# Routing by two words: token and gap are sent to the routed place, u is stored once in order

### Which function is being tuned?

```python
h = _layernorm(x, ln_g, ln_b).reshape(Tn, D)
top_vals, top_idx = jax.lax.top_k(h @ Wr, 2)            # 7 routed experts
gates = jax.nn.softmax(top_vals, axis=-1)
...
pos = jnp.sum(jnp.cumsum(onehot, axis=0) * onehot, axis=-1) - 1
keep = pos < CAPACITY                                   # 732 of 2048 * 2 * 1.25 / 7
xe = zeros.at[idx, pos_c].set(h[tok], mode='drop')
ye = einsum(silu(einsum(xe, W1)) * einsum(xe, W3), W2)
out = zeros.at[tok].add(ye[...] * gate) + silu(h @ W1s) * (h @ W3s) @ W2s
```

### Which lines change?

The table has two words a row, and only token and gap are sent there. It is cleared by one DMA. Each group's u is stored once, in order, in a tensor of its own, whose spare rows are zeroed. For a chunk GpSimd first gathers the two words of each slot (`ids`), then with the tokens as indices the rows of u (`gather`); the words lie in two sets, so those of the next expert can be gathered early. A last call of `ids` for an expert that does not exist reads row 0 of the table.

```diff
-    sent_d = nc.dram_tensor("sent_scratch", (SENT_ROWS + 2 * GT * 2 * P, UW), F32, kind="Internal").ap()
+    sent_d = nc.dram_tensor("sent_scratch", (SENT_ROWS + 2 * GT * 2 * P, 2), F32, kind="Internal").ap()
+    u_d = nc.dram_tensor("u_scratch", (T + SPARE * P, D), F32, kind="Internal").ap()
...
-        for k, at in enumerate((21, 23, 24, 31, 42, 46, 50, 54)):
+        for k, at in enumerate((24, 31, 42, 46)):
             put(0, -BEFORE, k, [("clear", at)])
...
             def next_res(b, q):
                 if q < 2:
                     load_res(b, q + 2)
+                sp.wait_ge(u_ok, OPEN + b * GB + (q + 1))
+                sp.sem_inc(sp_go, 1)
+                sp.dma_start(u_t[b * GB + q], u[q][:, :, 0:D]).then_inc(u_out[q], 16)
...
-                sp.dma_start(sent_t[:, k * CLEAR:(k + 1) * CLEAR, :],
-                             blank.rearrange("p (a w) -> p a w", a=1).broadcast_to([P, CLEAR, SPARE * UW])
-                             ).then_inc(none_in[k % 2], 16)
+                if k == 0:
+                    sp.dma_start(sent_t, blank).then_inc(none_in[0], 16)
+                else:
+                    sp.dma_start(u_spare[k - 1], zrow[:, :]).then_inc(none_in[k % 2], 16)
...
                         pool.indirect_dma_start(sent_d, bass.IndirectOffsetOnAxis(ap=sendto[:, q, t, c:c + 1], axis=0),
-                                                u[q][:, t, :], None).then_inc(sent[q], 16)
+                                                u[q][:, t, TOK:TOK + 2], None).then_inc(sent[q], 16)
...
+            def ids(e, part, par):
+                if not (isinstance(e, int) and e == 0):
+                    pool.wait_ge(ids_in[part], e * (16 * HALF))
+                pool.sem_inc(pool_go, 1)
+                v.tensor_copy(gcur[:, part, :], gidx[:, bass.ds(e * ST + part * HALF, HALF)]).then_inc(g_cur, 1)
+                pool.wait_ge(g_cur, e * 2 + (part + 1))
+                if not (isinstance(e, int) and e < 2):
+                    pool.wait_ge(e_dst, e * 2 + part - 3)
+                    pool.wait_ge(e_exp, e * 2 + part - 3)
+                pool.sem_inc(pool_go, 1)
+                for t in range(HALF):
+                    w = LASTW if part * HALF + t == ST - 1 else P
+                    pool.indirect_dma_start(sent_of(par, part)[0:w, t, :], None, sent_d,
+                                            bass.IndirectOffsetOnAxis(ap=gcur[0:w, part, t:t + 1], axis=0)
+                                            ).then_inc(ids_in[part], 16)
+
-            def gather(e, part):
+            def gather(e, part, par):
+                pool.wait_ge(ids_in[part], e * (16 * HALF) + 16 * HALF)
                 if not (isinstance(e, int) and e == 0):
                     pool.wait_ge(gathered[part], e * (16 * HALF))
                 pool.sem_inc(pool_go, 1)
-                v.tensor_copy(gcur[:, part, :], gidx[:, bass.ds(e * ST + part * HALF, HALF)]).then_inc(g_cur, 1)
-                pool.wait_ge(g_cur, e * 2 + (part + 1))
+                v.tensor_copy(gsrc[:, part, :], sent_of(par, part)[:, :, 0]).then_inc(g_src, 1)
+                pool.wait_ge(g_src, e * 2 + (part + 1))
...
                     w = LASTW if part * HALF + t == ST - 1 else P
-                    pool.indirect_dma_start(rows[0:w, part, t, :], None, sent_d,
-                                            bass.IndirectOffsetOnAxis(ap=gcur[0:w, part, t:t + 1], axis=0)
+                    pool.indirect_dma_start(rows[0:w, part, t, 0:D], None, u_d,
+                                            bass.IndirectOffsetOnAxis(ap=gsrc[0:w, part, t:t + 1], axis=0)
                                             ).then_inc(gathered[part], 16)
...
-            gather(0, 0)
-            gather(0, 1)
+            ids(0, 0, 0)
+            ids(0, 1, 0)
+            gather(0, 0, 0)
+            ids(1, 0, 1)
+            gather(0, 1, 0)
+            ids(1, 1, 1)
...
             def during(e, par):
                 release(e, 0)
-                gather(e + 1, 0)
+                gather(e + 1, 0, 1 - par)
                 scatter(e - 1, 1, 1 - par)
-                gather(e + 1, 1)
+                gather(e + 1, 1, 1 - par)
                 exps(e + 1, 0, 1 - par)
                 release(e, 1)
                 scatter(e, 0, par)
                 exps(e + 1, 1, 1 - par)
+                ids(e + 2, 0, par)
+                ids(e + 2, 1, par)
```

More of the change, by code:

```diff
@@ L72, in sandwich_kernel @@
     SPARE = 3
-    CLEAR = 4
     SENT_ROWS = 32 * SPARE * P
@@ L82, in sandwich_kernel @@
     x2_d = nc.dram_tensor("x2_scratch", (T, D), F32, kind="Internal").ap()
-    sent_d = nc.dram_tensor("sent_scratch", (SENT_ROWS + 2 * GT * 2 * P, UW), F32, kind="Internal").ap()
-    sent_t = sent_d[0:SENT_ROWS, :].rearrange("(r p k) w -> p r (k w)", p=P, k=SPARE)
+    sent_d = nc.dram_tensor("sent_scratch", (SENT_ROWS + 2 * GT * 2 * P, 2), F32, kind="Internal").ap()
+    sent_t = sent_d[0:SENT_ROWS, :].rearrange("(p r) w -> p (r w)", p=P)
+    u_d = nc.dram_tensor("u_scratch", (T + SPARE * P, D), F32, kind="Internal").ap()
+    u_t = u_d[0:T, :].rearrange("(g t p) d -> g p t d", p=P, t=GT)
+    u_spare = u_d[T:T + SPARE * P, :].rearrange("(k p) d -> k p d", p=P)
     y_d = nc.dram_tensor("y_scratch", (T + SPARE * P, D), F32, kind="Internal").ap()
@@ L207, in sandwich_kernel @@
         m_lo = sb("m_lo", [P, KC, D], F32R)
-        blank = early[:, 0:SPARE * UW]
+        blank = early[:, 0:2 * (SENT_ROWS // P)]
         lg = sb("lg", [P, 2 * GT, E])
@@ L222, in sandwich_kernel @@
         moved = sb("moved", [P, E, ST])
-        gidx = sb("gidx", [P, E * ST], U32)
+        gidx = sb("gidx", [P, (E + 1) * ST], U32)
         gcur = sb("gcur", [P, 2, HALF], U32)
+        gsrc = sb("gsrc", [P, 2, HALF], U32)
+        sent_of = lambda par, part: rows[:, part, HALF, par * 2 * HALF:(par + 1) * 2 * HALF].rearrange("p (t w) -> p t w", w=2)
         scur = sb("scur", [P, 2, 2, HALF], U32)
@@ L304, in sandwich_kernel @@
         gathered = [sem(f"gathered{i}") for i in range(2)]
+        ids_in = [sem(f"ids_in{i}") for i in range(2)]
+        g_src = sem("g_src")
+        u_out = [sem(f"u_out{i}") for i in range(GB)]
         added = [sem(f"added{i}") for i in range(2)]
@@ L332, in sandwich_kernel @@
         t_out = [sem(f"t_out{i}") for i in range(TX)]
-        NCONST = 21
+        NCONST = 22
         H_LOADS = 16 * (GB - 1)
@@ L493, in attend @@
                     steps[name](b, q)
-        CLEARS = 32 // CLEAR
+        CLEARS = 1 + SPARE
         block = ctx.enter_context(nc.Block())
@@ L673, in _ @@
             sp.wait_ge(ht_ps, OPEN + 2 * 2 * E)
+            for k in range(2):
+                sp.wait_ge(ids_in[k], 16 * HALF * (E + 1))
             for k in range(TX):
@@ L725, in _ @@
             made(v.memset(blank, 0.0), True)
-            made(v.iota(blank.rearrange("p (k w) -> p k w", w=UW)[:, :, TOK], [[1, SPARE]], base=T, channel_multiplier=SPARE,
+            made(v.memset(gidx[:, E * ST:(E + 1) * ST], 0))
+            made(v.iota(blank.rearrange("p (r k w) -> p r k w", k=SPARE, w=2)[:, :, :, 0], [[0, SENT_ROWS // (P * SPARE)], [1, SPARE]],
+                        base=T, channel_multiplier=SPARE,
                         allow_small_or_imprecise_dtypes=True))
@@ L779, in gather @@
                 pool.sem_inc(pool_go, 1)
-                v.tensor_copy(gcur[:, part, :], gidx[:, bass.ds(e * ST + part * HALF, HALF)]).then_inc(g_cur, 1)
-                pool.wait_ge(g_cur, e * 2 + (part + 1))
+                v.tensor_copy(gsrc[:, part, :], sent_of(par, part)[:, :, 0]).then_inc(g_src, 1)
+                pool.wait_ge(g_src, e * 2 + (part + 1))
                 if not (isinstance(e, int) and e == 0):
[L783 to L789, removed]
+                    pool.wait_ge(ht_ps, OPEN + e * 4 + part * 2 - 2)
                 pool.sem_inc(pool_go, 1)
@@ L792, in gather @@
                     w = LASTW if part * HALF + t == ST - 1 else P
-                    pool.indirect_dma_start(rows[0:w, part, t, :], None, sent_d,
-                                            bass.IndirectOffsetOnAxis(ap=gcur[0:w, part, t:t + 1], axis=0)
+                    pool.indirect_dma_start(rows[0:w, part, t, 0:D], None, u_d,
+                                            bass.IndirectOffsetOnAxis(ap=gsrc[0:w, part, t:t + 1], axis=0)
                                             ).then_inc(gathered[part], 16)
             def exps(e, part, par):
-                pool.wait_ge(gathered[part], e * (16 * HALF) + 16 * HALF)
+                pool.wait_ge(ids_in[part], e * (16 * HALF) + 16 * HALF)
                 if not (isinstance(e, int) and e < 2):
                     pool.wait_ge(e_gate, e * 2 + part - 3)
-                v.tensor_tensor(exd[:, par, part, :], ebase[:, :], rows[:, part, 0:HALF, GAP],
+                v.tensor_tensor(exd[:, par, part, :], ebase[:, :], sent_of(par, part)[:, :, 1],
                                 ALU.pow).then_inc(e_exp, 1)
@@ L828, in _ @@
             pool.wait_ge(r_idx, 1)
-            gather(0, 0)
```

(25 more changed lines are left out.)

### What did one profiled run look like?

One profiled execution on the slowest core, in us unless ns is written; L12 is line 12 of the kernel. 1 busy time (PEld: TensorE's weight loads), 2 busy tenths in 40 slices (PEclk: granted clock), 3 DMA queues, 4 the chain that ended last, 5 costly groups with the idle time before them and its releaser, 6 DMA issues.

```text
span 1168.6 us, 19491 instructions
## 1 busy us (share of the span) xinstructions
PE 1082.5 (93%) x6837; PEld 988.9 (85%) x6837; DVE 675.0 (58%) x1722; ACT 507.7 (43%) x891; POOL 368.4 (32%) x329
## 2 busy tenths in 40 slices
PE   7889899999969999899999799999999999999990
PEld 6878788898858898778898679999999999999870
DVE  7767565666724566655667323546455463545796
ACT  3334243443323443243454133535545454554664
POOL 3014370115530113360114641343354343222223
PEclk9999999999979999899999899999999999999995
DMA  8972360233440044252125223425153342236596
GB/s 296 336 246 100 118 195 6 73 126 114 143 142 19 28 136 140 95 181 91 54 73 185 78 72 125 128 52 142 30 139 79 84 116 55 68 106 182 184 338 236
DMA packets 87628, 149.30 MB, mean 128 GB/s; under 512 B 10612, under 2 KB 60920, under 8 KB 87552
## 3 DMA queue, kind: packets, MB, share of 16 engines
q1 hardware_dynamic: 71216, 120.84, 31.4%
q0 software_dynamic: 16336, 27.48, 9.2%
HBM read 81.58 MB, written 66.69 MB: 127 GB/s over the span
## 4 chain that ended last, share of the span: by engine, by line
PE 73%; DVE 12%; issue 6%; another core or an unknown queue 3%; ACT 3%; DMA 2%; POOL 1%; POOLq 0%; SPq 0%; DVEq 0%; ACTq 0%
PE bank L1073 22%; PE bank L1075 22%; PE bank L1074 22%; PE bank L1090 2%; DVE sb_st L1328 2%; PE bank L1203 1%; DVE sb_act L1629 1%; DVE sb_act_lo L1605 1%; PE bank L1192 1%; POOL sb_t_scale L865 1%; PE bank L1235 1%; DMA sb_ysb<-in_L_ffn_W2s_dram 1%; DVE sb_mv L1332 1%; PE bank L1145 1%
## 5 line engine op out<-in xcount | busy, mean ns | idle before, releaser
L1629 DVE TENSOR_TENSOR sb_act<-bank,sb_act 128x512 f32<-128x512 f32 (+2 forms) x240 | 148.7, 620 | 395.4 <-PE bank L1075 303.5
L1073 PE MATMUL bank<-sb_h_hi,sb_wup_lo 128*128 128x512 f32 (+2 forms) x960 | 358.5, 373 | 14.1 <-DVE sb_act L1629 5.2
L1075 PE MATMUL bank<-sb_h_hi,sb_wup_hi 128*128 128x512 f32 (+2 forms) x960 | 353.4, 368 | 0.0
L1074 PE MATMUL bank<-sb_h_lo,sb_wup_hi 128*128 128x512 f32 (+2 forms) x960 | 353.1, 368 | 0.2 <-issue 0.2
L1006 ACT ACTIVATE sb_act<-bank 128x512 f32<-128x512 f32 (+2 forms) x240 | 130.1, 542 | 439.2 <-PE bank L1075 324.1
L1073 PE MATMUL bank<-sb_wdn_hi,sb_act_lo 128*128 128x256 f32 (+1 forms) x848 | 247.5, 292 | 18.5 <-DVE sb_act_lo L1605 13.3
L1075 PE MATMUL bank<-sb_wdn_hi,sb_act_hi 128*128 128x256 f32 (+1 forms) x848 | 240.4, 283 | 0.4 <-issue 0.4
L1074 PE MATMUL bank<-sb_wdn_lo,sb_act_hi 128*128 128x256 f32 (+1 forms) x848 | 240.0, 283 | 0.4 <-issue 0.4
L1073 PEld LDWEIGHTS bank<-sb_h_hi,sb_wup_lo 128*128 128x128 f32 x960 | 183.1, 191 | 36.4 <-DVE sb_act L1629 7.6
L1075 PEld LDWEIGHTS bank<-sb_h_hi,sb_wup_hi 128*128 128x128 f32 x960 | 182.6, 190 | 23.4
L1074 PEld LDWEIGHTS bank<-sb_h_lo,sb_wup_hi 128*128 128x128 f32 x960 | 183.1, 191 | 18.2 <-issue 0.5
(11 more groups left out here) (222 smaller groups left out, 1281.4 us busy)
## 6 DMA issues: line engine op xcount, KB each, us to landing
sb_xin<-in_L_ffn_W_dram SPq DMA_DIRECT2D x28, 512.0 KB
sent_scratch<-sb_early SPq DMA_DIRECT2D x8, 1548.0 KB, 8.8
sb_x<-in_L_attn_x_dram SPq DMA_DIRECT2D x16, 512.0 KB
x_scratch<-sb_x SPq DMA_DIRECT2D x16, 512.0 KB, 4.0
sb_xin<-in_L_attn_x_dram SPq DMA_DIRECT2D x14, 512.0 KB
sb_xin<-in_x_turned_dram SPq DMA_DIRECT2D x14, 512.0 KB, 4.1
y_scratch<-sb_ysb SPq DMA_DIRECT2D x14, 512.0 KB
sb_xn<-in_L_ffn_W_dram SPq DMA_DIRECT2D x14, 512.0 KB
```

The lines of the kernel that those rows point to most:

```text
L1073: t_.matmul(o, a_lo, b_hi, start=start, stop=False, skip_group_check=True)
L1074: t_.matmul(o, a_hi, b_lo, start=False, stop=False, skip_group_check=True)
L1075: return t_.matmul(o, a_hi, b_hi, start=False, stop=stop, skip_group_check=True)
L1629: v.tensor_tensor(act[:, m % 2, 0:c.w], bank[(4 if c.wide and m % 2 else 0) + 1][:, 0:c.w], act[:, m % 2, 0:c.w], ALU.mult).then_inc(act_o ...
```

### What were the times without the change?

| | us |
|---|---|
| median of 3 runs | 1186.58 |
| the profiled execution's own time | 1170.33 |
| its span in the trace | 1168.6 |
| TensorE busy | 1082.5 (93%) |
| VectorE busy | 675.0 (58%) |
| ScalarE busy | 507.7 (43%) |
| GpSimd busy | 368.4 (32%) |

### What was expected?

The matrix engine was taken to bound the kernel (busy 1082.5 of 1168.6 us), so only its gaps could change. The terms -1.5 - 5 + 2.5 gave -4 us and a forecast of 1178 us, range 1152 to 1200.

### Did it help?

The edit cost 1.8% of the run time.

The kernel after takes 1184.34 us (median of 10 runs, 1179.24 to 1187.69), beside 1170.54 us for the kernel before (10 runs, 1156.8 to 1200.58): 13.8 us more. The ratio of the undisturbed runs is 1.0182 with an interval of 1.0138 to 1.0226; it is larger than the ratio of the medians because it leaves out the runs of the kernel before that are over 1.5% above its fastest. I had forecast 1178 us and a gain of 4 us. The 1178 stands on a time before of 1182 us: three runs had a median of 1186.58 then, ten have 1170.54.

What follows compares the result with a forecast made beforehand.

Steps and rivals of the forecast that it cites:

- Shared chunks: In the shared chunks, sends carry 8 bytes per row instead of 1032, loading the queue less; estimated gain 5 us.
- The waits for an unknown queue: ScalarE stands 4 to 8 us, eight times, within bursts of sends, 35 us in all; 5 us estimated back.
- Opening: At the start, eight clears (12.7 MB) go, so the last weight load delays ScalarE less; about 1.5 us back.
- First expert: Before the first expert's transposes, gathering words and then rows lands later: 2 to 3 us of stall.
- Later experts: After the first expert, about 24 us in hand covers some 8 us more GpSimd work per expert; no change.
- The way to slower that I named: Words and rows wait behind the scatters in all 14 routed chunks, 2.5 us each, 35 us: about 1218 us.

### Why was the prediction wrong?

**The main cause.** The kernel after is slower because its 8-byte sends go to neighbouring places, 8 bytes apart in a table of 0.1 MB, and while they run packets of the plain queue and of the instruction queues are held up. Packets of the plain queue that took over 1 us between 60 and 700 us rose from 23 to 408, the longest from 1.48 to 5.90 us. Writing the same 8 bytes 64 bytes apart, in a table of 0.9 MB that eight small DMAs clear, and changing nothing else, brought the slow packets to 22 and the time from 1184.34 to 1172.48 us: a ratio of 1.0041 (0.9988 to 1.0094) to the kernel before, where 8 bytes apart gave 1.0182 (1.0138 to 1.0226). Sending whole rows again gave 1166.78 us and 0.9995. So the runs show what costs the time; the way from the slow packets to TensorE's waits they show only in part, as said at the end of this section.

**Shared chunks: the step that failed.** I expected the sends to load the DMA engines less because they carry 8 bytes a row and not 1032, and put 5 us of gain on it. The measured term is a loss: the last send was issued 11.8 us later than before (689.12 and 677.34 us), of the 16.2 us by which the profiled span grew. The five traces of other variants, with the words farther apart, whole rows sent, or the store of u alone added, have it between 660.6 and 674.7 us. I priced a DMA by its bytes. In the trace, the engines' share in a burst of sends stayed high (0.96 before, 0.93 after) while the rate fell from 285 to 156 GB/s. With the words 64 bytes apart 161 GB/s took 0.53. The Trainium skill (DMA: Bandwidth & Descriptors, Specifications) says that transfers under 512 bytes are done as read-modify-write. As a rule on size alone it would price the 8-byte sends alike at any distance; at 64, 512 and 1032 bytes they left 22, 35 and 23 slow packets, at 8 bytes 408, so here the distance, or the size of the table that grows with it, decided and not the size of the write.

**The waits for an unknown queue.** I had seen ScalarE stand 35 us for a releaser that the profile does not name, always within bursts of sends, took it for a queue, and the sends' bytes for a possible reason. The kernel's text has ScalarE wait there for counts of TensorE and VectorE, not for a queue. Before its activation of the first product it stood 34.9 us before and 36.2 us after; in the runs with few slow packets (22 to 36) it stood 34.4 us with whole rows sent again, 41.0 and 50.2 us with the words 64 and 1032 bytes apart, and 27.1 us with the store of u alone. So that sum follows neither the bytes nor the slow packets.

**Opening.** I expected 1.5 us back from the clears that no longer delay the last weights. The load left the chain of waits, and ScalarE's next step on it came 0.75 us earlier (34.26 instead of 35.01): the right sign, half the size. By 74 us even that was gone, as the two kernels stood level there.

**First expert.** I expected 2 to 3 us of waiting from the gather in two steps. TensorE waited 3.33 us, and the granted clock was 0.57 from 711 to 715 us; together the lag behind the kernel before grew by 4.6 us, from 11.8 to 16.4. The mechanism held; the size was low by the clock and by the words' landing. It depends on when TensorE comes there: with whole rows sent it came earlier and waited 7.50 us, with the words 64 bytes apart 1.69 us, and with the words 512 or 1032 bytes apart it did not wait.

**Later experts.** Nothing was expected, and nothing was lost: TensorE is busy for all 339.00 us from 711 to 1050, with GpSimd at 184.56 us instead of 120.95, and the lag stays at 16.4 us there.

**The way to slower that I named** was words and rows waiting behind the scatters in every routed chunk, 35 us; the loop shows none of it. The loss came instead from the shared chunks, where I had looked only at who waits for a send and not at what the sends do to the loads beside them. Nor was it the added store of u: on the kernel before, that store alone gave 1166.38 us, a ratio of 1.0049 (1.0006 to 1.0092).

**The number.** The forecast of 1178 us lies near the 1184.34 by luck. A gain of 4 us from the 1186.58 known then would have been 1182.6, and more runs put the kernel before at 1170.54; a start that was too high covered a gain that turned out a loss of 13.8 us.

Not settled: by which waits the slow packets cost TensorE its time. A 512 KB load of the turned x that ScalarE needs had taken 4.7 us, and took 7.8 and, the next time, 12.4 us with the words 8 bytes apart; but TensorE stood only 0.43 and 1.37 us within 6 us after ScalarE's longest wait for it. With the words 64 bytes apart that load took 3.7 us, and TensorE was still busy for only 15.65 of the 20 us from 160 to 180 us (15.67 in the kernel after). The one stall that the kernel after has alone is in the burst around 510 us: TensorE stood 9.6 us there, against 2.41 in the kernel before and in the five other variants, and the granted clock was 0.53 from 523 to 534 us. ScalarE stood 10.25 us in the same stall, and the profile names no releaser. Waits of ScalarE as long (11.5 us with whole rows, 11.6 and 19.3 us with the words 64 and 1032 bytes apart) stand elsewhere in traces with few slow packets, so that this stall comes from them is argued from its place, not shown.

### What carries over to other kernels?

A scatter of few bytes is not cheap because it is few bytes: where indirect DMAs write neighbouring words of a small table, set the words apart (64 bytes were enough here, in a table that grew to 0.9 MB) before counting the saved traffic as a gain. Price it by what happens to the loads beside it: compare the DMA share with the GB/s of the same stretch, since a share of 0.93 at 156 GB/s, where 0.53 goes with 161 GB/s, shows it at once. And a gather in two steps puts a second issue and landing (15.8 us instead of 3.9 between the last send and the first gather of rows here) into whatever waits for the first result; hide it before the first consumer, since later ones have a chunk in hand.

### What did the runs show of the hardware?

- While 8-byte DMA writes went 8 bytes apart, packets of the plain queue took up to 5.90 us (1.48 before), and 16 KB instruction packets up to 3.25 us (1.96 before); at 64 bytes apart the longest were 1.42 and 1.51 us. All are from 60 to 700 us.
- The writes' own packets stayed short, most under 0.03 us, so the queue that causes it does not show it: its share of the engines over the whole run fell from 9.2% to 5.8%.
- The kernel after varies less from run to run (1179.24 to 1187.69) than the kernel before (1156.8 to 1200.58). No run here says why.
